# Zero products in TensorE's opening gaps, the constants' load between x's two loads, one output product and one head's transposes moved in a three-stage fp32 block on eight Trainium2 cores

## The chip, the cores and the metric

The kernel runs on the 8 cores of one Trainium2 chip, one program for all, with no traffic between them. A run's time is the device time of the slowest core, in microseconds (us). Several runs of the same kernel are summed up by their median.

## What is computed

x has shape (2, 1024, 256). Three residual stages follow one another: half a feed-forward block, attention, half a feed-forward block with the same weights.

```python
x = x + 0.5 * ffn(layernorm(x))
x = x + attn(layernorm(x))
x = x + 0.5 * ffn(layernorm(x))

def ffn(y):
    y = fwht(y * SU_ug) / 64
    h = silu(y @ W_gate.T * (Wscale_ug[1024:] * 64)) * (y @ W_up.T * (Wscale_ug[:1024] * 64))
    h = fwht(h * SU_dp) / 64
    return h @ W_down.T * (Wscale_dp * 64)

def attn(y):                      # 16 heads of 128
    q, k, v = y @ Wq.T, y @ Wk.T, y @ Wv.T
    s = clip(q k^T / sqrt(128), -1024, 1024) + alibi_and_causal_mask
    return softmax(s) v, projected by Wo
```

## The kernel before

Four cores share one row of the batch. Each computes the first feed-forward block for all 1024 tokens of its row, and attention and the last block for its own 256 tokens. Most products are split into three (`mm3`, lines 69 to 71): both operands are kept as a high part (written by ScalarE, ACT) and a low part (written by VectorE, DVE), and high x high, high x low and low x high are accumulated on TensorE (PE).

The order of the work is one list, `SCHEDULE`, written out by hand by `schedule()`. Each of the five engines walks through it and issues what it has to do for each step; semaphores alone hold an engine back. A step that stands earlier in the list is therefore earlier on every engine that has a part in it, and on SyncE's queue (SP), which issues nearly all loads: a `weight` step issues the load of the weight three places further on in the list of weights, once GpSimd (POOL) has split the weight of this step.

The places around the change:

- **The opening.** `warm_up` is three products of 128x512 zeros on TensorE (L1347). SP loads x's first two tiles (`xs`, first L1031), x's next two, then three parts of the gate and up weights (`raw_ug`), the down weights (`raw_dn`) and the rest; ScalarE's queue loads `small`, which holds the identity, the Hadamard matrix and the scale vectors (L1435). When x is there, VectorE takes its statistics (`ln1_stats`, L492), GpSimd the reciprocal root, VectorE normalizes (`ln1_apply`, L536), TensorE transposes (`ln1_turn`, L549), ScalarE and VectorE split (L558, L569), TensorE multiplies by the Hadamard matrix (`had1`, L612), and the result is split again (L620, L626) and goes into the gate and up products (`up_gate`, L69 to L71 with `ffn_y_t`). This is done for tiles 0 and 1 apart. VectorE's sums of `raw_dn` (`dn_sum`, L1616) stand ahead of the second tile's last split (L626).
- **Between the first block and attention.** `ln2_turn` 1 transposes the last 512 tokens (L549), after which ScalarE copies the core's own tokens (`near_bias`, L1551) and splits the keys (L558). `q_items` (L1258) and `a_items` (L1252) make queries and then queries times Wk for the first heads. `turn` u transposes the softmax rows of unit u (L1183), ScalarE takes the high part (L1515) and VectorE the low one (L1702). A unit is a group of four heads ("quad") by one of eight groups of query tokens; `turn` 1 belongs to unit 1.
- **The last two quads.** In a quad, step `g` 0 to 7 has ever longer rows of scores, so the small ones give TensorE little work beside VectorE's and ScalarE's. `out` is the product with Wo of one pair of heads (`bank<-w_split,q_t` or `z_t`, 12 products of 128x256 into bank 6), `mix` is probabilities times values. `scores` and `bias` (L1670, L1687) make and mask the scores, `exp` (L1496) and `norm` (L1798, L1114) the softmax. `weight o 4` (Wo of pair 4) can be split only when `out` 3 has used the same slot.
- SP's read of the second feed-forward block's weights, 2 MB (`q_abs<-w_dn_spill`, L1073), is issued at the step `scores` of quad 3's second unit, after two loads of Wv (`raw_qk`).

`bank_user_before`, `steps` and the tables behind them are worked out of `SCHEDULE`; the semaphores' targets follow the new order by themselves.

Of the kernel before, what the change touches and what calls it, by code (L numbers as in the profile page):

```python
# [29 lines left out]
P = 128  # L30
# [13 lines left out]
QUADS = H // QUAD  # L44
# [52 lines left out]
def schedule():  # L97

    out = []
    add = lambda *step: out.append(step)  # L100
# [23 lines left out]
    add("ln1_apply", 0)  # L124
    add("ln1_stats", 1)
    add("ln1_turn", 0)
    add("ug_hi", 0)
    add("ln1_apply", 1)
    add("ug_lo", 0)
    add("had1", 0)  # L130
    add("ln1_turn", 1)
    add("up_gate", 0, 0)
    add("ug_hi", 1)
    add("ug_lo", 1)
# [105 lines left out]
    add("ln2_apply", 3)  # L240
    add("bias", 2)
    add("ln2_turn", 1)
    add("bias", 3)
    q_items(0, 0, 1)
    q_items(0, 1, 1)
    add("turn", 1)
    add("exp", 2)
    add("norm", 2)
    a_items(0, 0, 1)
# [7 lines left out]
    for u in range(HG, UNITS):  # L257
        quad, g = divmod(u, KT)
        before, after = 2 * (quad - 1), 2 * (quad + 1)
        if quad > 1 and g == 0:  # L260
            add("mix", quad - 1, 0, 0)
        if quad > 1 and g == (1 if quad == QUADS - 1 else 0):
            add("mix", quad - 1, 0, 1)
        add("scores", u)
        if u == HG:
            add("turn", 3)
        add("bias", u)
        if u == HG:
            add("weight", "k", 2)
        if u == KT:  # L270
            add("mix", 0, 0, 1)
        if u >= HG + LAG:
            add("turn", u - LAG)

        if quad > 0:
            if g == 5:
                add("item", "z", quad - 1, before, None)
                add("weight", "v", before + 1)
            if g == 6:
                if quad < QUADS - 1:  # L280
                    add("out", before)
                    add("weight", "o", before + 1)
                add("item", "z", quad - 1, before + 1, None)
                if quad < QUADS - 1:
                    add("weight", "v", before + 2)
            if g == 7 and quad < QUADS - 1:
                add("out", before + 1)
                add("weight", "o", before + 2)

        if quad == 0:  # L290
            if g == 4:
                q_items(1, 2, None)
                add("weight", "q", 3)
                add("mix", 0, 0, 0)
            if g == 5:
                a_items(1, 2, None)
                q_items(1, 3, None)
            if g == 6:
                a_items(1, 3, None)
        elif quad < QUADS - 1:  # L300
            if g == 0:
                q_items(quad + 1, after, None)
            if g == 1:
                a_items(quad + 1, after, None)
                q_items(quad + 1, after + 1, None)
            if g == 2:
                a_items(quad + 1, after + 1, None)
        add("exp", u)

        if quad > 0 and g in (3, 4):  # L310
            add("mix", quad - 1, 1, g - 3)
        add("norm", u)

        weights = []
        if u in QUAD2_WEIGHTS:
            weights += QUAD2_WEIGHTS[u]
        if 0 < quad < QUADS - 2 and g in (3, 4):
            weights += [(kind, 2 * (quad + 2) + g - 3) for kind in "qk"]
        if quad == QUADS - 1 and g in (1, 2):
            weights += [("o", PAIRS - 3)] if g == 1 else [("o", PAIRS - 1), ("o", PAIRS - 2)]  # L320
        for w in weights:
            add("weight", *w)
        if u == HG + 2:
            add("value", 1)
        if quad > 0 and g == 0:
            add("next_bias", quad)
        if quad < QUADS - 1 and g == 5:
            add("near_bias", quad + 1)
# [59 lines left out]


SCHEDULE = schedule()  # L390


# [376 lines left out]
def build(nc, x, ug, dn, ws_dp, wq, wk, wv, wo, c_small, c_bias, out):  # L769
    spill = nc.dram_tensor("w_dn_spill", [P, 2 * JC * D], F32).ap()  # L770
    whole = ExitStack()
    with whole:
# [3 lines left out]
        bank = [b[:, :] for b in psum]  # L776


        small = sb("small", [P, 2 * P + NV])
# [16 lines left out]
        own_x = sb("own_x", [P, QT, D])  # L796
# [42 lines left out]
        with ExitStack() as first:  # L839
            fb = lambda n, shape, dt=F32: first.enter_context(nc.sbuf_tensor(n, shape, dt))  # L840
            xs, y1 = fb("xs", [P, KT, D]), fb("y1", [P, TT, D])
# [174 lines left out]
        @block.sync  # L1016
        def _(sp):
            w_views = {"q": wq, "k": wk, "v": wv, "o": wo}

            def load_weight(n):  # L1020
                if n >= RAW:
                    sp.wait_ge(w_lo, n - RAW + 1)
                kind, pair = WEIGHTS[n]
                sp.dma_start(w_raw[:, n % RAW, :], w_views[kind][pair])\
                    .then_inc(w_in[n % RAW], 16)

            def load_ug(j):
                sp.dma_start(raw_ug[:, j, :], ug[j]).then_inc(ug_in[j], 16)

            for n in range(2):  # L1030
                sp.dma_start(xs[:, 2 * n:2 * n + 2, :], x[n]).then_inc(x_in[n], 16)  # L1031
            for n in range(3):
                load_ug(n)
            sp.dma_start(raw_dn[:, :, :], dn).then_inc(dn_in, 16)
            for j in range(3, JC):
                load_ug(j)
            sp.dma_start(ws_rows[:, :], ws_dp).then_inc(ws_in, 16)
            for n in range(2, 4):
                sp.dma_start(xs[:, 2 * n:2 * n + 2, :], x[n]).then_inc(x_in[n], 16)
            sp.dma_start(bias[:, :], c_bias).then_inc(bias_in, 16)  # L1040

            for kind, *a in SCHEDULE:
                if kind == "fold_lo" and a[0] == JC // 2 - 1:
                    sp.wait_ge(fold_lo, len(FOLDS))
                    sp.dma_start(spill, w_dn.bitcast(F32).rearrange("p a j o -> p (a j o)"))\
                        .then_inc(spilled, 16)
                elif kind == "first_weights":
                    sp.wait_ge(fold_lo, len(FOLDS))
                    sp.wait_ge(ug_lo, JC)
                    for pair in range(RAW_PAIRS):  # L1050
                        for kind in "qk":
                            sp.dma_start(raw_split(kind, pair), w_views[kind][pair])\
                                .then_inc(raw_w_in[kind, pair], 16)
                    for n in range(RAW):
                        load_weight(n)
                elif kind == "weight" and WEIGHTS.index(tuple(a)) + RAW < len(WEIGHTS):
                    load_weight(WEIGHTS.index(tuple(a)) + RAW)
                elif kind == "finish" and a[1] == 1:
                    sp.wait_ge(x1_done, 2 * (a[0] + 1))
                    for i in range(HG):  # L1060
                        sp.dma_start(own_x[i * OWN:(i + 1) * OWN, a[0], :], xs[0:OWN, a[0] * HG + i, :])\
                            .then_inc(own_in, 16)
                elif kind == "scores" and a[0] == 2 * KT:
                    sp.wait_ge(ffn1.up_done, G * JC)
                    for j in range(ALONE):
                        sp.dma_start(raw_ug2[:, j, :, :, :].rearrange("p k c n -> p (k c n)"), ug[j]).then_inc(ug2_in, 16)
                elif kind == "scores" and a[0] == (QUADS - 1) * KT + 1:
                    sp.wait_ge(item_done, item_no("q", QUADS - 1, PAIRS - 2, None) + 1)
                    for k in range(2):
                        sp.dma_start(raw_qk[:, k, :], wv[PAIRS - 2 + k]).then_inc(late_v_in, 16)  # L1070
                    sp.wait_ge(s_done, last_score(QUADS - 2))
                    sp.wait_ge(spilled, 16)
                    sp.dma_start(w_dn2.bitcast(F32).rearrange("p a j o -> p (a j o)"), spill)\  # L1073
                        .then_inc(dn2_in, 16)
                elif kind == "finish2":
                    sp.wait_ge(y_out, a[0] + 1)
                    sp.dma_start(out[a[0] * P:(a[0] + 1) * P, :], out_sb[:, a[0], :]).then_inc(out_done, 16)
            sp.wait_ge(out_done, 16 * QT)
            sp.wait_ge(spilled, 16)
# [53 lines left out]
        def _(pe):  # L1133
# [208 lines left out]
            def warm_up():  # L1342

                pe.wait_ge(zeros_set, 1)
                zeros = own_x[:, :, :].rearrange("p t d -> p (t d)")
                for _ in range(WARM_UP):
                    nc.tensor.matmul(bank[0], zeros[:, 0:P], zeros, start=True, stop=True)  # L1347

            def fold(k):
                pe.wait_ge(dn_paired, 2 * (k + 1))  # L1350
# [8 lines left out]
            for kind, *a in SCHEDULE:  # L1359
                if kind == "warm_up":  # L1360
                    warm_up()
                elif kind == "dn_fold":
                    fold(*a)
                elif kind == "ln1_turn":
# [67 lines left out]

        @block.scalar
        def _(act):
            act.dma_start(small[:, :], c_small).then_inc(small_in, 16)  # L1435
            act.wait_ge(halves_set, 1)
            nc.scalar.activation(scrap[:, :], minus_half[:, :], ACT.Silu)

# [445 lines left out]
```

## Time and profile before

| | |
|---|---|
| median of 3 runs | 289.51 us (289.05 to 290.07) |
| the profiled execution, its own time | 290.57 us |
| span of its slowest core (core 3), first to last instruction | 288.8 us |
| spans of the 8 cores | 285.2 to 288.8 us |
| TensorE's matmuls busy | 277.7 us, 96% of the span, 1762 instructions |
| VectorE, ScalarE, GpSimd busy | 181.5 us, 145.2 us, 73.5 us |
| chain that ended last, by engine | PE 88%, DVE 6%, DMA 2%, ACT 1%, issue 1% |

The profiled execution is 1.8 us longer than the span of its slowest core. A row of the trace reads: start and busy time in us, engine, line of the kernel, operation, output<-input, shape, how many; in brackets the idle time of the engine just before it and what ended it. The matmul counts in rows are of hardware instructions: one fp32 product of this kernel is two of them, one transpose or one fp32r product is one. The granted clock (PEclk) is the share of TensorE's full 2.4 GHz: 1.00 is 2.4 GHz and 0.50 is 1.2 GHz. Each core's times count from its own first instruction.

### The profile page before, as it was taken

What the parts mean: (1) busy time and instruction counts of PE and PEld (TensorE: products, weight loads), DVE (VectorE), ACT (ScalarE), POOL (GpSimd) and SP (SyncE); (2) the same over time, 40 slices, a digit from 0 to 9 for tenths busy, and PEclk for the clock granted to TensorE, in tenths of its full rate; (3) what the DMA queues carried; (4) which work ended last, traced back from release to release, by engine and by line L of the source; (5) the groups of instructions that cost most, each with busy time, mean ns of one, the idle gap of its engine ahead of it and who ended that gap; (6) DMA issues with size and microseconds to landing.
All of it is one profiled execution on the core that took longest, in us unless ns stands there. A gap on an engine that the chain in (4) does not pass through costs nothing.

```text
span 288.8 us, 4844 instructions; the slowest of 8 cores (285.2 to 288.8 us)
## 1 busy us (share of the span) xinstructions
PE 277.7 (96%) x1762; PEld 247.6 (86%) x1762; DVE 181.5 (63%) x451; ACT 145.2 (50%) x328; POOL 73.5 (25%) x87
## 2 busy tenths in 40 slices
PE   7599999999999989999999999999999999999996
PEld 2498788888889779989889899889978899989995
DVE  2779997575434876888548658446684476423563
ACT  2446454337525185688445667225673265333541
POOL 0100002024200326584048531115644132000000
PEclk9689999999999999999999999999999999999999
DMA  6970000971100003141023350001293000000001
GB/s 164 281 247 2 1 0 28 273 264 39 36 0 2 18 3 93 52 111 39 2 73 100 85 180 1 2 0 36 75 284 155 0 1 2 0 2 0 0 2 36
DMA packets 8470, 19.45 MB, mean 67 GB/s; under 512 B 1024, under 2 KB 1792, under 8 KB 8064
## 3 DMA queue, kind: packets, MB, share of 16 engines
q1 hardware_dynamic: 8304, 19.01, 21.8%
q10 hardware_dynamic: 144, 0.14, 0.7%
q8 instruction: 14, 0.23, 0.3%
q14 instruction: 8, 0.07, 0.1%
HBM read 16.53 MB, written 2.36 MB: 65 GB/s over the span
## 4 chain that ended last, share of the span: by engine, by line
PE 88%; DVE 6%; DMA 2%; ACT 1%; issue 1%; POOL 0%; DVEq 0%; ACTq 0%; POOLq 0%
PE bank L69 24%; PE bank L71 24%; PE bank L70 24%; PE bank L1183 5%; PE bank L720 2%; DMA xs<-in_x 2%; PE bank L612 2%; PE bank L1258 1%; PE bank L1312 1%; PE bank L1355 1%; PE bank L1199 1%; PE bank L549 1%; DVE prob L1687 1%; DVE p_t L1702 1%; DVE ln_stats L492 1%
## 5 line engine op out<-in xcount | busy, mean ns | idle before, releaser
L1114 POOL TENSOR_SCALAR prob<-prob,inv_sum 128x128 f32<-128x128 f32 (+7 forms) x32 | 23.9, 747 | 89.4 <-DVE inv_sum L1798 89.3
L1108 POOL TENSOR_TENSOR w_split<-w_raw,w_split 128x512 fp32r<-128x512 f32 x26 | 33.4, 1292 | 22.4 <-ACT w_split L1469 22.4
L69 PE MATMUL bank<-keys,q_abs 128*128 128x512 f32 (+2 forms) x88 | 31.6, 359 | 0.3 <-DVE q_abs L1660 0.3
L71 PE MATMUL bank<-keys,q_abs 128*128 128x512 f32 (+2 forms) x88 | 30.7, 349 | 0.0
L70 PE MATMUL bank<-keys,q_abs 128*128 128x512 f32 (+2 forms) x88 | 30.6, 348 | 0.0
L1515 ACT ACTIVATE p_t<-bank 128x384 fp32r<-128x384 f32 (+3 forms) x48 | 21.4, 473 | 17.6 <-PE bank L1183 17.6
L69 PE MATMUL bank<-p_t,value 128*128 128x512 f32 (+2 forms) x80 | 30.0, 374 | 0.2 <-DVE p_t L1702 0.2
L1496 ACT ACTIVATE prob<-prob,minus_max 128x128 f32<-128x128 f32 (+7 forms) x32 | 24.8, 775 | 8.9 <-DVE minus_max L1687 8.8
L71 PE MATMUL bank<-p_t,value 128*128 128x512 f32 (+2 forms) x80 | 28.9, 361 | 0.0
L70 PE MATMUL bank<-p_t,value 128*128 128x512 f32 (+2 forms) x80 | 28.8, 360 | 0.0
L69 PE MATMUL bank<-ffn_y_t,w_ug 128*128 128x512 f32 (+1 forms) x72 | 28.0, 389 | 0.2 <-DVE ffn_y_t L626 0.2
L1702 DVE TENSOR_TENSOR p_t<-bank,p_t 128x384 fp32r<-128x384 f32 (+3 forms) x48 | 24.1, 529 | 6.2 <-ACT p_t L1515 6.2
L70 PE MATMUL bank<-ffn_y_t,w_ug 128*128 128x512 f32 (+1 forms) x72 | 27.0, 376 | 0.0
L71 PE MATMUL bank<-ffn_y_t,w_ug 128*128 128x512 f32 (+1 forms) x72 | 27.0, 375 | 0.0
L1670 DVE TENSOR_SCALAR bank<-bank 128x512 f32<-128x512 f32 (+3 forms) x48 | 25.8, 556 | 1.3 <-PE bank L71 1.1
L1709 DVE TENSOR_TENSOR mixed<-bank,mixed 128x512 fp32r<-128x512 f32 x12 | 8.3, 691 | 24.8 <-ACT mixed L1524 24.8
L1183 PE MATMUL bank<-small,prob 128*128 128x128 f32 x144 | 21.1, 273 | 1.0 <-DVE p_t L1702 0.7
L1183 PEld LDWEIGHTS bank<-small,prob 128*128 128x128 f32 x144 | 16.8, 141 | 2.9 <-issue 1.5
L69 PEld LDWEIGHTS bank<-keys,q_abs 128*128 128x128 f32 x88 | 16.6, 189 | 1.9 <-DVE q_abs L1660 0.5
L506 POOL TENSOR_TENSOR ln_rstd<-ln_var,minus_half 128x2 f32<-128x2 f32 (+1 forms) x10 | 6.8, 679 | 44.4 <-DVE ln_var L499 44.4
L657 DVE SCALAR_TENSOR_TENSOR ffn_hid<-bank,small,ffn_silu 128x512 f32<-128x512 f32 x16 | 12.0, 749 | 9.7 <-PE bank L71 7.8
L71 PEld LDWEIGHTS bank<-keys,q_abs 128*128 128x128 f32 x88 | 16.5, 188 | 1.8
(175 smaller groups left out, 734.8 us busy)
## 6 DMA issues: line engine op xcount, KB each, us to landing
raw_ug<-in_ug SPq DMA_DIRECT2D x12, 256.0 KB, 6.3
w_dn_spill<-q_abs SPq DMA_DIRECT2D x1, 2048.0 KB, 9.8
w_raw<-in_wo SPq DMA_DIRECT2D x8, 256.0 KB, 3.1
q_abs<-w_dn_spill SPq DMA_DIRECT2D x1, 2048.0 KB, 10.1
w_raw<-in_wv SPq DMA_DIRECT2D x6, 256.0 KB, 3.6
w_raw<-in_wq SPq DMA_DIRECT2D x6, 256.0 KB, 2.6
w_raw<-in_wk SPq DMA_DIRECT2D x6, 256.0 KB, 2.7
xs<-in_x SPq DMA_DIRECT2D x4, 256.0 KB, 8.3
```

What stands on the lines that cost most here:

```text
L69: nc.tensor.matmul(out, lhs[HI], rhs[HI], start=start, stop=False, **kw)
L70: nc.tensor.matmul(out, lhs[HI], rhs[LO], start=False, stop=False, **kw)
L71: return nc.tensor.matmul(out, lhs[LO], rhs[HI], start=False, stop=stop, **kw)
L657: nc.vector.scalar_tensor_tensor(self.hid[:, n % 2, :], self.up_ps[n % 2][:, 0:self.tokens], self.vec[:, j:j + 1], self.silu[:, n % 2, :], ...
L1108: nc.gpsimd.tensor_tensor(split(*a, LO), w_raw[:, n % RAW, :], split(*a, HI).bitcast(F32), ALU.subtract).then_inc(w_lo, 1)
L1114: nc.gpsimd.tensor_scalar(row, row, inv_sum[:, u % KT:u % KT + 1], 1.0, ALU.mult, ALU.mult)\
L1183: last = nc.tensor.transpose(turn_bank(k)[:, i * P:(i + 1) * P], prob[:, u % PROBS, t * P:(t + 1) * P], ident[:, :])
L1496: nc.scalar.activation(row, row, ACT.Exp, scale=-1.0, bias=minus_max[:, g:g + 1], accum_out=row_sum[:, g:g + 1]).then_inc(exp_done, 1)
L1515: nc.scalar.activation(turned_place(u, n, HI)[:, tiles, :], turned[:, tiles, :], ACT.Copy)\
L1670: nc.vector.tensor_scalar(ps, ps, CLIP, -CLIP, ALU.min, ALU.max).then_inc(clip_done, 1)
L1702: nc.vector.tensor_tensor(turned_place(u, n, LO)[:, tiles, :], turned[:, tiles, :], turned_place(u, n, HI)[:, tiles, :].bitcast(F32), ALU. ...
L1709: nc.vector.tensor_tensor(mixed[:, LO, c, cols], bank[4 + c], mixed[:, HI, c, cols].bitcast(F32), ALU.subtract).then_inc(mix_lo, 1)
```

## The change

1. After `warm_up`, four products of 128x128 zeros (`keep_warm`); after `ln1_turn` 0 six; after `ln1_turn` 1 four. All go to bank 1, which the first gate product of the second unit writes only later, and nothing reads them.
2. `small` is loaded by SP between x's first and second load, no longer by ScalarE's queue.
3. `turn` 1 stands right behind `ln2_turn` 1 instead of behind the query items.
4. `out` 3 with `weight o 4` stands in quad 3's unit with g = 2 instead of quad 2's with g = 7.

```diff
     add("ln1_turn", 0)
+    add("keep_warm", 6)
...
     add("ln1_turn", 1)
+    add("keep_warm", 4)
...
     add("ln2_turn", 1)
+    add("turn", 1)
     add("bias", 3)
     q_items(0, 0, 1)
     q_items(0, 1, 1)
-    add("turn", 1)
...
+        late_out = quad == QUADS - 1 and g == 2
+        if late_out:
+            add("out", before - 1)
...
-            if g == 7 and quad < QUADS - 1:
+            if g == 7 and quad < QUADS - 2:
                 add("out", before + 1)
                 add("weight", "o", before + 2)
+            if late_out:
+                add("weight", "o", before)
...
-            for n in range(2):
-                sp.dma_start(xs[:, 2 * n:2 * n + 2, :], x[n]).then_inc(x_in[n], 16)
+            sp.dma_start(xs[:, 0:2, :], x[0]).then_inc(x_in[0], 16)
+            sp.dma_start(small[:, :], c_small).then_inc(small_in, 16)
+            sp.dma_start(xs[:, 2:4, :], x[1]).then_inc(x_in[1], 16)
...
+                keep_warm(4)
+
+            def keep_warm(products):
+
+                zeros = own_x[:, :, :].rearrange("p t d -> p (t d)")
+                for _ in range(products):
+                    nc.tensor.matmul(bank[1][:, 0:P], zeros[:, 0:P], zeros[:, 0:P], start=True, stop=True)
...
         def _(act):
-            act.dma_start(small[:, :], c_small).then_inc(small_in, 16)
```

**TensorE at the opening**, before and after (`own_x` is the zeros, `small,y` the transposes, `signed,had` the Hadamard products, `ffn_y_t,w_ug` the first gate product):

```order
L1347 MATMUL bank<-own_x 128x512 x3
L549 MATMUL bank<-small,y 128x128 x4
L612 MATMUL bank<-signed,had 128x256 x8
L549 MATMUL bank<-small,y 128x128 x4
L69 MATMUL bank<-ffn_y_t,w_ug 128x256
```

```order
L1355 MATMUL bank<-own_x 128x512 x3
L1362 MATMUL bank<-own_x 128x128 x4
L556 MATMUL bank<-small,y 128x128 x4
L1362 MATMUL bank<-own_x 128x128 x6
L619 MATMUL bank<-signed,had 128x256 x8
L556 MATMUL bank<-small,y 128x128 x4
L1362 MATMUL bank<-own_x 128x128 x4
L69 MATMUL bank<-ffn_y_t,w_ug 128x256
```

Three groups of zero products now stand in TensorE's order, each ahead of real work that must wait for them.

**SP's queue in the last two quads**, before and after (`w_raw` is a staging slot for a weight, `raw_qk` takes the last two pairs' Wv, `w_dn_spill` is the 2 MB read):

```order
L1066 DMA raw_ug<-in_ug 128x512 x4
L1024 DMA w_raw<-in_wo 128x512 x4
L1070 DMA raw_qk<-in_wv 128x512 x2
L1073 DMA q_abs<-w_dn_spill 128x4096
L1024 DMA w_raw<-in_wv 128x512
```

```order
L1074 DMA raw_ug<-in_ug 128x512 x4
L1031 DMA w_raw<-in_wo 128x512 x3
L1078 DMA raw_qk<-in_wv 128x512 x2
L1081 DMA q_abs<-w_dn_spill 128x4096
L1031 DMA w_raw<-in_wo 128x512
L1031 DMA w_raw<-in_wv 128x512
```

The last load of Wo (pair 6) moved behind the 2 MB read, and the read no longer stands behind that load's wait for a free slot.

**ScalarE in quad 3**, units 26 and 27 (`w_split<-w_raw` x2 are the weights of pairs 7 and 6, `prob` the exponentials, `p_t` the turned rows), before and after:

```order
L1515 ACTIVATE p_t<-bank 128x3x128
L1496 ACTIVATE prob,row_sum<-prob,minus_max 128x384
L1469 ACTIVATE w_split<-w_raw 128x512 x2
L1515 ACTIVATE p_t<-bank 128x128
L1496 ACTIVATE prob,row_sum<-prob,minus_max 128x512
L1524 ACTIVATE mixed<-bank 128x512
```

```order
L1531 ACTIVATE p_t<-bank 128x3x128
L1485 ACTIVATE w_split<-w_raw 128x512
L1512 ACTIVATE prob,row_sum<-prob,minus_max 128x384
L1485 ACTIVATE w_split<-w_raw 128x512 x2
L1531 ACTIVATE p_t<-bank 128x128
L1512 ACTIVATE prob,row_sum<-prob,minus_max 128x512
```

The split of Wo's pair 4 now stands ahead of the 384-wide row; before, it stood in quad 2's last unit.

## Rows read from the trace of the kernel before

**Rows 1.** Spans and mean granted clock of two cores.
```profile
core 0: 285.4 us, clock 1.000
core 3: 288.8 us, clock 0.988
```
**Rows 2.** The fold's products (L1355) on core 0, then core 3.
```profile
L1355 PE MATMUL bank<-sum_dn,small x8: 590/592/592, 32.3 to 42.4; 128*128 128x512 f32 x8
...
L1355 PE MATMUL bank<-sum_dn,small x8: 590/592/592, 35.7 to 45.8; 128*128 128x512 f32 x8
```
**Rows 3.** Timeline of core 3, the opening, TensorE and what starts it.
```profile
1.44 5.14 PE L1347 MATMUL bank<-own_x 128*128 128x512 f32 x6 [1.44 <-DVE own_x L1730]
...
6.09 0.75 DVE L492 BATCH_NORM_STATS2 ln_stats<-xs 128x6 f32<-128x256 f32 x2 [4.70 <-DMA xs<-in_x]
...
9.11 0.71 PE L549 MATMUL bank<-small,y 128*128 128x128 f32 x4 [2.52 <-DVE y L536]
...
10.85 2.04 PE L612 MATMUL bank<-signed,had 128*128 128x256 f32 x8 [1.02 <-DVE signed L569]
...
13.92 0.55 PE L69 MATMUL bank<-ffn_y_t,w_ug 128*128 128x256 f32 x1 [0.17 <-DVE ffn_y_t L626]
```
**Rows 4.** Timeline of core 0, the same stretch.
```profile
1.44 4.28 PE L1347 MATMUL bank<-own_x 128*128 128x512 f32 x6 [1.44 <-DVE own_x L1730]
...
3.84 0.75 DVE L492 BATCH_NORM_STATS2 ln_stats<-xs 128x6 f32<-128x256 f32 x2 [2.45 <-DMA xs<-in_x]
...
6.86 0.63 PE L549 MATMUL bank<-small,y 128*128 128x128 f32 x4 [1.14 <-DVE y L536]
...
8.60 1.19 PE L612 MATMUL bank<-signed,had 128*128 128x256 f32 x8 [1.11 <-DVE signed L569]
...
9.62 0.60 PE L549 MATMUL bank<-small,y 128*128 128x128 f32 x4
...
10.90 0.36 PE L69 MATMUL bank<-ffn_y_t,w_ug 128*128 128x256 f32 x1 [0.68 <-DVE ffn_y_t L626]
...
13.36 1.30 DVE L1616 TENSOR_TENSOR sum_dn<-raw_dn 128x512 f32<-128x512 f32 x2 [1.14 <-DMA raw_dn<-in_dn]
...
15.47 0.36 PE L69 MATMUL bank<-ffn_y_t,w_ug 128*128 128x256 f32 x1 [0.53 <-DVE ffn_y_t L626]
```
**Rows 5.** Windows of core 3: length, TensorE busy, granted clock, DMA share, GB/s.
```profile
9.70:13.10 3.40, 2.38 (x11) 0.50 0.94 278
```
**Rows 6.** Issues of DMAs over the whole kernel: KB each, us to landing.
```profile
small<-in_c_small ACTq DMA_DIRECT2D x1, 141.0 KB, 5.5
```
**Rows 7.** Timeline of core 3, queries and scores between the first block and attention.
```profile
101.95 2.02 PE L1258 MATMUL bank<-near_bias,raw_qk 128*128 128x128 f32 x16 [0.63 <-ACT near_bias L1551]
...
103.53 0.69 DVE L1670 TENSOR_SCALAR bank<-bank 128x512 f32<-128x512 f32 x1
...
107.04 0.44 PE L69 MATMUL bank<-keys,q_abs 128*128 128x384 f32 x1 [0.28 <-DVE q_abs L1660]
```
**Rows 8.** Timeline of core 3, end of quad 2 and start of quad 3, TensorE.
```profile
204.60 0.36 PE L69 MATMUL bank<-w_split,q_t 128*128 128x256 f32 x1
...
206.11 0.39 PE L69 MATMUL bank<-p_t,value 128*128 128x512 f32 x1
...
214.08 1.06 PE L1183 MATMUL bank<-small,prob 128*128 128x128 f32 x8 [0.55 <-DVE p_t L1702]
...
216.96 0.47 PE L69 MATMUL bank<-p_t,value 128*128 128x512 f32 x1 [0.16 <-DVE p_t L1702]
```
**Rows 9.** Timeline of core 3, the weights of quad 3 and ScalarE.
```profile
215.00 1.30 POOL L1108 TENSOR_TENSOR w_split<-w_raw,w_split 128x512 fp32r<-128x512 f32 x1
...
216.40 1.14 ACT L1469 ACTIVATE w_split<-w_raw 128x512 fp32r<-128x512 f32 x2
...
221.83 0.60 ACT L1524 ACTIVATE mixed<-bank 128x512 fp32r<-128x512 f32 x1 [2.65 <-PE bank L1199]
```
**Rows 10.** DMA issues of core 3 from 196 to 222 us: KB, us to landing.
```profile
q_abs<-w_dn_spill SPq DMA_DIRECT2D x1, 2048.0 KB, 10.1
...
w_raw<-in_wv SPq DMA_DIRECT2D x1, 256.0 KB, 4.2
```

More of the change, by code:

```diff
@@ L1361, in _ @@
                     warm_up()
+                elif kind == "keep_warm":
+                    keep_warm(*a)
                 elif kind == "dn_fold":
```

## The prediction, written before the changed kernel was run

> **What bounds the kernel now.** I first read the spans of the cores: core 3, which sets the time, takes 288.8 us and core 0 takes 285.4 [rows 1]. All cores run the same program on the same amount of data, so the question is where 3.4 us arise. The same product, the first of the fold, starts at 32.3 us on core 0 and at 35.7 on core 3 [rows 2]: all of the difference is there by 32 us, and 253 us later it is still 3.4. From then on TensorE works without a break that matters, and every core runs the same rigid chain. So the slowest core is the one with the slowest opening, and what is saved in the rigid part is saved by all cores.
>
> The opening of the two cores differs in two ways. First, x arrives late: its statistics start at 6.09 us on core 3 and at 3.84 on core 0 [rows 3, 4], 2.25 us apart. Second, the clock: core 3 runs at half clock (0.50, the lower level of 1.2 GHz) from 9.7 to 13.1 [rows 5], after TensorE had waited 2.52 us for the normalized x between its zero products and its first transposes [rows 3]. Core 0 waited 1.14 us at that place and kept the full clock, 1.000 over its whole span [rows 1, 4]. The eight Hadamard products show the price: 2.04 us on core 3, 1.19 on core 0.
>
> What would core 3 take at full clock? Core 0 needs 10.90 - 3.84 = 7.06 us from x to the first gate product and 15.47 - 10.90 = 4.57 to the first product of the second tile, of which 0.53 is a wait: VectorE stands 1.14 us for the down weights ahead of the split it needs [rows 4]. Without that, 4.04. The rest of core 0's span is 285.4 - 15.47 = 269.9. A core whose x comes at 6.09 would be late enough to find the down weights there, and take 6.09 + 7.06 + 4.04 + 269.9 = 287.1. Core 3 takes 288.8, so **the half clock costs it 1.7 us**.
>
> **The change, part by part.**
>
> *Zero products.* One 128x128 fp32 product costs 2.02 / 8 = 0.25 us by the eight query products (16 instructions) with their latency, 0.23 in a stream, at full clock [rows 7]; at half clock I take twice that. Four behind the warm-up are 0.9 us: core 3's gap of 2.52 shrinks to 1.6. Core 0's gap of 1.14 swallows them. A core whose warm-up ends as late as core 3's, 6.58, but whose x comes as early as core 0's, pays about 0.7, and is still over a microsecond ahead of the late core: no cost. Six behind the first transposes are 1.4 us, where core 0 is idle for 8.60 - 7.49 = 1.11, plus some 0.2 of the modelled end of the transposes: they fit to 0.1. Four behind the second transposes are 0.9, and there 10.90 - 9.62 - 0.43 (four transposes' streaming, half of an fp32 product each) = 0.85 is free [rows 4]. I take +0.1 for both together, bounded by 0 and 0.4. In return TensorE has real gaps nowhere but ahead of the first transposes. If that keeps the clock, core 3 gains the 1.7.
>
> The Trainium skill ("TensorE: Matmul & The Clock Gate", "Why this matters for your kernels") warns only of gaps between bursts of matmuls that are longer than any of this opening. By that rule core 3 should have kept its clock, and the zero products would gain nothing; the trace disagrees, since the clock fell after a gap of 2.52 us.
>
> *`small` behind x's first half.* Today it shares the DMA engines with x: 141 KB [rows 6] beside x's 256 KB, and both land together. Alone, x's first part can come earlier by at most the share of `small`, 141/397 = 36%, of the time its bytes flow, about 1.3 us on core 0 and 3.4 on core 3 if I take everything after 1.8 to 2.5 us: 0.4 to 1.2. It may also be 0, if what delays a core is not the bytes. I take 0.3. x's second half and the weights are issued one issue slot (0.4 us) later. The second half's statistics come 2.8 us after the first's on VectorE, so that is hidden; if it were not, it would cost at most those 0.4. `small` itself is needed only by the transposes, 3.0 us after x. The down weights have the same bytes ahead of them as before: the floor of the early cores, core 0's 285.4, stays.
>
> *`turn` 1.* TensorE waits 0.63 us for the own tokens ahead of the query products, and two transposes (0.2 us) now fall into this gap. But the next thing TensorE waits for is the split of the queries on VectorE, at 107.04, and VectorE has been busy without a break since 103.53 [rows 7]. The low part of the turn (one of the same operations) stays on VectorE, only earlier. It is a reordering within the bounding stretch: 0. Bounds: a gain of the 0.28 wait, a loss of 0.4 if ScalarE's copy, now ahead of the raw queries, holds them up.
>
> *`out` 3.* Its 12 products take 206.11 - 204.60 = 1.5 us at the end of quad 2, where TensorE is the bound. They move to just ahead of the eight transposes at 214.08, for which TensorE waits 0.55 us, and 0.16 more is waited at 216.96 [rows 8]; each wait is seen from a modelled end, so the true hole is some 0.15 larger. Everything between is drawn ahead by up to 1.5 us as far as VectorE and ScalarE follow, and then 1.5 us of products give them time to catch up. At best both holes go: 1.0. At worst the earlier turns wait for the splits and nothing is won: 0. I take 0.7, the two waits as shown.
>
> What hangs on it: `weight o 4` moves with it on ScalarE and GpSimd, one operation each, and the load of pair 6's Wo now waits for the split of pair 5 (GpSimd, 215.0 to 216.3) and stands behind the 2 MB read. The load that was there in the trace landed in 4.2 us [rows 10]. So the new one would land by 220.5, while ScalarE wants it at about 217 [rows 9] and stands still. ScalarE's next work that TensorE waits for is the copy of the mix at 221.83, with 2.65 us idle before it; 1.8 us of work lies between. All in all it fits with nothing to spare, and the read itself starts earlier now, as SP need not wait for the freed slot first. Priced at 0; the wait behind it would be TensorE's for the turned rows and mixes, several products later.
>
> **Sum**, against the profiled execution (290.57 us, 1.8 over its slowest span): -1.7 (clock) + 0.1 (zero products) - 0.3 (x) - 0 (`turn` 1) - 0.7 (`out` 3) = -2.6, so 288.0. The median of the runs, 289.51, is 1.1 below that execution, as its slowest core had a better opening. I take half of this to be an earlier x, which stays, and half a smaller loss of clock, which the change would have taken anyway: 288.0 - 0.5 = **287.5 us**. The floor is the early core: 285.4 + 1.8 - 0.7 = 286.5, less some luck of 0.2: 286.3.
>
> **Rivals.**
> 1. *The clock still falls on the late core.* The gap ahead of its first transposes remains 1.6 us. Core 3 then loses about as much as before: the zero products run at half clock in front of its Hadamard products, but TensorE is then busy throughout and may regain the clock sooner. For it: core 3's gap is only partly filled. Against: core 0's 1.14 did no harm. Time: 289.51 - 0.3 - 0.7 = 288.5, to 289.0.
> 2. *`out` 3 wins nothing*, as splits pace the start of quad 3: 287.5 + 0.7 = 288.2. For it: ScalarE and VectorE have work through most of it. Against: two visible holes.
> 3. *Slower: zero products at half clock.* On the core that decides, ten of them lie between x's transposes and the first gate product. With the clock gone at the first transposes, six cost 2.7 us where 1.02 is idle, and four cost 1.8 where 0.17 is [rows 3]: +3.3 us. With the 1.0 won elsewhere, 289.5 + 3.3 - 1.0 = 291.8. It decides as soon as the clock stays at 0.50 through both groups. Against: TensorE works without gaps in between, which is when core 3's clock came back before.
> 4. *Gaps of this kind are harmless*, as the rule of the Trainium skill above has it, and something else lowered the clock, so that only `out` 3 and x's share count. From the rows the time is that of rival 1, 288.5, with which I count it.
>
> **Chances.** Forecast 0.63, rival 1 with 4 0.20, rival 2 0.09, rival 3 0.05, the rest 0.03 other. A measurement can tell about 0.3% from no change, 0.87 us, so faster is under 288.64. Forecast and rival 2 lie there, and half of rival 1: **faster 0.81, same 0.12, slower 0.07**. The range runs from the floor, 286.3, to the worse end of rivals 1 and 2, 288.8.
>
> **What would show it.** All eight cores at a granted clock of 1.00 or close to it up to 17 us; the slowest span 286 to 286.5; Hadamard products of 1.2 us on every core; first gate product about 7.1 us after x; x's statistics earlier by some tenths. In quad 3 no wait of 0.55 at the eight transposes, and a distance from the first score of quad 3 to the end that is shorter by 0.7 than the row before, after allowing for the moved 1.5. The forecast is wrong if a late core still shows 0.50 there, if the fold's first product still lies 3 us apart between cores, or if ScalarE's wait for Wo of pair 6 turns up as a wait of TensorE behind 221 us.

## The result and the profile after

The changed kernel takes **288.34 us** (median of 14 runs, 287.62 to 288.99), the kernel before 289.62 us beside it (13 runs): ratio 0.9964, 95% interval 0.9947 to 0.9980. It is faster by 0.4%, 1.0 us by the ratio and 1.3 by the medians, where 289.51 - 287.5 = 2.0 were forecast. The profiled execution takes 288.64 us, with a slowest span of 285.8. Four executions of 305 us and more, in which cores of one die ran at a clearly lower clock than the others, three of the kernel before and one of an experiment, are left out of every median here.

All cores now have the full clock, and their spans lie within 1.5 us, where they lay within 3.6. The view of spans and granted clocks of the changed kernel, against [rows 1]:

```profile
core 0: 284.7 us, clock 1.000
core 1: 285.1 us, clock 1.000
core 2: 285.0 us, clock 1.000
core 3: 284.3 us, clock 1.000
...
core 6: 285.8 us, clock 1.000
```

The slowest span is 285.8, just under the 286 to 286.5 that the prediction looked for, and 3.0 us shorter than core 3's 288.8. The time of the execution fell by only 290.57 - 288.64 = 1.9 us. So 1.1 us came back outside the span, that is, in the part of an execution's time that its slowest core's span does not cover: 1.8 us lay there before, and 2.8 now. That is the first thing to follow.

The opening of core 6, the slowest now, in its timeline (it answers to [rows 3, 4]):

```profile
3.97 0.75 DVE L499 BATCH_NORM_STATS2 ln_stats<-xs 128x6 f32<-128x256 f32 x2 [2.58 <-DMA xs<-in_x]
...
6.99 0.63 PE L556 MATMUL bank<-small,y 128*128 128x128 f32 x4
...
7.41 0.75 DVE L499 BATCH_NORM_STATS2 ln_stats<-xs 128x6 f32<-128x256 f32 x2 [0.57 <-DMA xs<-in_x]
...
9.21 1.19 PE L619 MATMUL bank<-signed,had 128*128 128x256 f32 x8 [0.25 <-DVE signed L576]
...
14.19 1.29 DVE L1632 TENSOR_TENSOR sum_dn<-raw_dn 128x512 f32<-128x512 f32 x2 [1.33 <-DMA raw_dn<-in_dn]
...
15.40 0.74 DVE L633 TENSOR_TENSOR ffn_y_t<-bank,ffn_y_t 128x256 fp32r<-128x256 f32 x2
...
16.29 0.36 PE L69 MATMUL bank<-ffn_y_t,w_ug 128*128 128x256 f32 x1 [0.65 <-DVE ffn_y_t L633]
```

Read it from the top. x is there at 3.97. The transposes start without a wait, the Hadamard products wait 0.25 us and take 1.19, the time of the full clock. What is late next are the down weights: VectorE stands 1.33 us for them at 14.19, with the split that TensorE needs queued behind, and TensorE waits 0.65 us for that split at 16.29. In front, x's second half is waited for 0.57 us, which the prediction had called hidden. Core 6 is the only one of the eight whose TensorE waits at that split.

Core 1 shows what the first four zero products do where the warm-up ends late:

```profile
1.44 5.49 PE L1355 MATMUL bank<-own_x 128*128 128x512 f32 x6 [1.44 <-DVE own_x L1746]
...
3.69 0.75 DVE L499 BATCH_NORM_STATS2 ln_stats<-xs 128x6 f32<-128x256 f32 x2 [2.31 <-DMA xs<-in_x]
...
6.72 1.31 PE L1362 MATMUL bank<-own_x 128*128 128x128 f32 x8
...
7.87 0.60 PE L556 MATMUL bank<-small,y 128*128 128x128 f32 x4
```

x came at 3.69, so by core 0's distance [rows 4], 3.02 us from statistics to transposes, the transposes could have started at 6.71. The warm-up and the four zero products behind it occupy TensorE until 7.87, 1.16 us later.

Between the first block and attention (core 6, timeline; against [rows 7]):

```profile
99.45 2.02 PE L1266 MATMUL bank<-near_bias,raw_qk 128*128 128x128 f32 x16 [0.41 <-ACT near_bias L1567]
...
104.34 0.45 PE L69 MATMUL bank<-keys,q_abs 128*128 128x384 f32 x1
```

The wait of 0.63 is 0.41 now, and the one of 0.28 is gone.

In the last two quads (core 6, timeline; against [rows 8, 9]):

```profile
204.66 0.84 PE L1191 MATMUL bank<-small,prob 128*128 128x128 f32 x6 [0.20 <-DVE p_t L1718]
...
211.12 1.03 PE L1191 MATMUL bank<-small,prob 128*128 128x128 f32 x8
...
213.97 0.47 PE L69 MATMUL bank<-p_t,value 128*128 128x512 f32 x1 [0.16 <-DVE p_t L1718]
...
215.28 0.63 ACT L1485 ACTIVATE w_split<-w_raw 128x512 fp32r<-128x512 f32 x1 [0.75 <-DMA w_raw<-in_wo]
...
218.84 0.60 ACT L1540 ACTIVATE mixed<-bank 128x512 fp32r<-128x512 f32 x1 [2.06 <-PE bank L1207]
```

The wait of 0.55 at the eight transposes is gone. One of 0.20 has appeared at six transposes that stand earlier, and the 0.16 is still there. ScalarE waits 0.75 us for pair 6's Wo, behind the 2 MB read. It then has 2.06 us idle ahead of the next copy, and TensorE's rows from 214 to 222 us show no wait.

### The profile page after: what moved, and what is told of

Same layout as the page of the kernel before. It is cut to its first block, busy times and chain, and to the rows that moved or that the text cites. A ratio compares the mean times of both kernels' runs of the same rounds, so it can differ in the third digit from the quotient of the medians.

```text
span 285.8 us, 4900 instructions; the slowest of 8 cores (284.3 to 285.8 us)
## 1 busy us (share of the span) xinstructions
PE 278.1 (97%) x1790; PEld 248.7 (87%) x1790; DVE 181.1 (63%) x451; ACT 144.4 (51%) x328; POOL 73.7 (26%) x87
## 4 chain that ended last, share of the span: by engine, by line
PE 85%; DVE 6%; DMA 4%; issue 1%; ACT 1%; SPq 1%; POOL 0%; DVEq 0%
PE bank L69 24%; PE bank L71 23%; PE bank L70 23%; PE bank L1191 5%; DMA raw_dn<-in_dn 4%; PE bank L727 2%; DVE prob L1703 1%; PE bank L1320 1%; PE bank L1370 1%; PE bank L1207 1%; DVE p_t L1718 1%; PE bank L556 1%; PE bank L619 1%; PE bank L1346 1%; PE bank L1266 1%
## 5 line engine op out<-in xcount | busy, mean ns | idle before, releaser
L69 PE MATMUL bank<-ffn_y_t,w_ug 128*128 128x512 f32 (+1 forms) x72 | 27.5, 382 | 0.6 <-DVE ffn_y_t L633 0.6
L71 PE MATMUL bank<-ffn_y_t,w_ug 128*128 128x512 f32 (+1 forms) x72 | 26.6, 369 | 0.0
L70 PE MATMUL bank<-ffn_y_t,w_ug 128*128 128x512 f32 (+1 forms) x72 | 26.6, 369 | 0.0
```

The source lines that it names most:

```text
L69: nc.tensor.matmul(out, lhs[HI], rhs[HI], start=start, stop=False, **kw)
L70: nc.tensor.matmul(out, lhs[HI], rhs[LO], start=False, stop=False, **kw)
L71: return nc.tensor.matmul(out, lhs[LO], rhs[HI], start=False, stop=stop, **kw)
```

## The experiments

The first four kernels ran on one chip, the last four on another. Every run also lists the span of each core, so that two numbers can be told apart: the slowest span, and the time outside it.

| kernel | median us (runs) | ratio (95%) | median slowest span | time outside it, mean |
|---|---|---|---|---|
| the kernel before, beside the first four | 289.69 (22) | - | 287.70 | 2.05 |
| the kernel before, once more | 289.62 (11) | 1.0000 (0.9984 to 1.0016) | 287.60 | 2.14 |
| zero products alone | 288.23 (6) | 0.9952 (0.9937 to 0.9967) | 285.90 | 2.37 |
| `small` alone | 288.12 (5) | 0.9949 (0.9935 to 0.9963) | 286.00 | 2.13 |
| `turn` 1 and `out` 3 alone | 288.81 (11) | 0.9975 (0.9957 to 0.9993) | 287.00 | 2.05 |
| the kernel before, beside the last four | 289.51 (18) | - | 287.50 | 2.06 |
| the changed kernel again | 288.22 (11) | 0.9954 (0.9936 to 0.9971) | 285.40 | 2.70 |
| without the first four zero products | 287.52 (6) | 0.9936 (0.9915 to 0.9957) | 285.35 | 2.15 |
| down weights' sums later | 288.10 (8) | 0.9950 (0.9932 to 0.9968) | 285.25 | 2.65 |
| both of these | 287.43 (6) | 0.9925 (0.9901 to 0.9948) | 285.15 | 2.17 |

In the changed kernel's first 14 runs the two numbers are 285.50 and 2.80.

**The kernel before, unchanged.** No edit.

> The kernel before, unchanged, so that each of its runs comes with the spans and clocks of its cores. Theory (what a run takes beyond its slowest span is not fixed: it is small when one core is far behind the others, since a core whose x comes late by its own clock has then started early, and it is 2.2 to 3.4 us when all cores are equal, as in the changed kernel): the slowest spans scatter from 286.5 to 289, time minus slowest span falls as the slowest span grows, from about 2.8 to 1.8. Rival (the profiled execution of before was merely a bad one): time minus slowest span is about 1.8 throughout or scatters without regard to the span, and the typical slowest span is 287 or less. Both: time the same as before, ratio 1.000.

The time outside the span is 1.98 to 2.35 us in its 11 runs, wherever the slowest span lies between 286.4 and 288.5. The theory that the changed kernel's 2.8 is the flip side of more even spans (a core that gets x late had started early, so a long span goes with a short remainder) asks for a strong falling relation. The correlation in the three sets of runs of the kernel before is -0.03, -0.07 and -0.22. And the last kernel of the table, whose cores lie closest together (0.75 us between fastest and slowest on average), has 2.17. That theory fell. The remainder goes with the program, not with how even the cores are.

**Zero products alone.** The kernel before with

```diff
     add("ln1_turn", 0)
+    add("keep_warm", 6)
...
     add("ln1_turn", 1)
+    add("keep_warm", 4)
...
+                keep_warm(4)
```

> The kernel before with the fourteen zero products alone. Theory: granted clock 1.00 on nearly all cores, slowest span down by 1 to 1.7 us against before, but time down by only 0.4 to 0.8 us (ratio 0.997 to 0.9985), since the cores that lost their clock were those with late x and an early start. Rival (spans carry over one to one): time down by 1.2 us or more, ratio 0.996 or less. Second rival (the early cores lose what the late ones gain): ratio 1.000 or above.

The slowest span falls by 1.7 to 1.8 us, from 287.6 or 287.7 to 285.9, the size that the prediction had given the clock, and in all six runs every core is at a granted clock of 0.998 or more. In windows of core 5 (length, then busy TensorE, weight load, VectorE, ScalarE, GpSimd, granted clock, DMA share, GB/s), which answer to [rows 5]:

```profile
9.70:13.10 3.40, 3.40 (x32) 3.40 (x30) 3.40 (x9) 2.11 (x6) 0.12 (x1) 1.00 0.97 280
```

TensorE is busy for all 3.40 us at 1.00, where core 3 was at 0.50. Filled gaps keep the clock, with x still as late as before (its statistics start at 4.47 us on average over the eight cores, 4.46 in the kernel before). The Trainium skill ("TensorE: Matmul & The Clock Gate", "Why this matters for your kernels") warns only of gaps between matmul bursts longer than any of this opening; by it these products would win nothing. The runs disagree, by 1.7 us of the slowest span. The median falls by 1.5, since the time outside the span rose to 2.37 on average, with 2.99 in one run and 2.15 to 2.38 in the other five.

**`small` alone.** The kernel before with

```diff
-            for n in range(2):
-                sp.dma_start(xs[:, 2 * n:2 * n + 2, :], x[n]).then_inc(x_in[n], 16)
+            sp.dma_start(xs[:, 0:2, :], x[0]).then_inc(x_in[0], 16)
+            sp.dma_start(small[:, :], c_small).then_inc(small_in, 16)
+            sp.dma_start(xs[:, 2:4, :], x[1]).then_inc(x_in[1], 16)
...
-            act.dma_start(small[:, :], c_small).then_inc(small_in, 16)
```

> The kernel before with only the load of the constants moved between x's two loads. If the load took room from x: x's statistics start at 3.6 to 4.0 us on every core instead of 3.7 to 6.1, and the clock falls on fewer cores; time down by 0.3 to 0.8 us. If x's lateness was no matter of those bytes: statistics scatter as before up to 5 or 6 us, ratio 1.000.

This alone wins 1.5 us, where the prediction's term was 0.3. x's statistics start at 3.73 to 6.09 us (mean 4.49) on the 32 profiled cores of kernels that load `small` on ScalarE's queue, and at 3.34 to 4.14 (mean 3.73) on 48 cores of those that load it on SP's queue behind x's first half. It is the late x that disappears, and with it most of the loss of clock, though not all. Core 1 of this kernel (spans and clock, timeline of TensorE, and a window as above):

```profile
core 1: 285.9 us, clock 0.994
```

```profile
6.73 0.63 PE L549 MATMUL bank<-small,y 128*128 128x128 f32 x4 [0.18 <-DVE y L536]
8.87 1.58 PE L612 MATMUL bank<-signed,had 128*128 128x256 f32 x8 [1.51 <-DVE signed L569]
10.24 1.05 PE L549 MATMUL bank<-small,y 128*128 128x128 f32 x4
```

```profile
9.70:13.10 3.40, 3.23 (x16) 2.86 (x16) 3.26 (x8) 2.19 (x5) 0.00 (x0) 0.54 1.05 299
```

Its transposes waited 0.18 us only, its Hadamard products 1.51, and from 9.7 to 13.1 the granted clock is 0.54. So the gap of 2.52 ahead of the transposes, which the prediction had pointed at, isn't the only one that counts: this core lost the clock without it. Nor does the size of single gaps decide: core 2 of this execution lost it with waits of 0.73 and 1.10 us at these two places (mean clock 0.994), core 3 kept it with 0.96 and 1.11 (1.000). On average 1.6 cores of a run have a mean clock of 0.992 to 0.994 here and none 0.988; in the kernel before 3.5 and 1.4.

**`turn` 1 and `out` 3 alone.** The kernel before with

```diff
     add("ln2_turn", 1)
+    add("turn", 1)
...
-    add("turn", 1)
...
+        late_out = quad == QUADS - 1 and g == 2
+        if late_out:
+            add("out", before - 1)
...
-            if g == 7 and quad < QUADS - 1:
+            if g == 7 and quad < QUADS - 2:
...
+            if late_out:
+                add("weight", "o", before)
```

> The kernel before with only turn 1 and out 3 moved. These lie in the stretch that every core runs alike, so spans and time should go down together: by 0.57 us by the comparison of the two traces (0.22 for turn 1, 0.35 for out 3), ratio 0.998. If they don't carry over to the time: ratio 1.000. The forecast had 0.7, all of it from out 3.

The slowest span falls by 0.7 us and the time by 0.7 by the ratio, 0.9 by the medians, with the time outside the span unchanged. The clock is still uneven, as it should be:

```profile
core 3: 287.2 us, clock 0.988
...
core 5: 286.1 us, clock 0.994
```

The cleaner measure is the rigid part, from the fold's first product [rows 2] to the end of TensorE's last product. It takes 250.25 to 250.46 us on the 16 cores of the two profiles of the kernel before, 249.76 to 249.94 on the eight cores of this one, and 249.76 to 249.90 on the 16 of the two profiles of the changed kernel: 0.53 less on average. Of it 0.2 are there by the scores of [rows 7] (71.3 us behind the fold's first product before, 71.1 after), so belong to `turn` 1, and the other 0.35 or so come behind, so belong to `out` 3.

**The changed kernel again**, beside the next three, without an edit.

> The changed kernel, unchanged, beside the kernel before and with the spans of both. What is asked is where the saving goes between span and time. Theory (the time around the span belongs to the occasion of the measurement, not to the kernel): time minus slowest span is the same for both kernels here, about 2.1 us as on the four kernels just run; slowest span 285.5 against 287.6, so time 287.6 and ratio 0.993. Rival (it belongs to the changed kernel, whose cores are all alike): time minus slowest span is 2.8 for the changed kernel and 2.1 for the one before; time 288.3, ratio 0.9955.

It repeats the result: 2.70 us outside the span (2.04 to 3.55). In the record of the DMA queues behind the last instruction of a core there is one difference. Core 3, from 283 us to the end of the record, and below it core 2:

```profile
q8 instruction: 1, 0.02, 1.7%
q14 instruction: 1, 0.01, 0.5%
```

```profile
q14 instruction: 1, 0.01, 0.5%
```

On core 3 a packet of q8 (16 KB of instructions) is read 2.2 us after the core's last instruction; on core 2 none is. The profile page of the changed kernel counts 14 such packets inside the span (`q8 instruction: 14, 0.23`), so this is a fifteenth. It is there on 9 of the 32 profiled cores of the three kernels with all 14 zero products (zero products alone, the changed kernel twice, sums later: four executions), read 1.8 to 2.3 us after the last instruction. The trace's record of the clock goes on for 2.97 to 3.57 us after the last instruction on the eight of them that have one, and for 2.02 to 2.55 on the 66 other cores that have one. The packet is on none of the 48 profiled cores of the kernels with no or ten zero products.

**Without the first four zero products.** The changed kernel with

```diff
-                keep_warm(4)
```

> The changed kernel without the four zero products behind the warm-up; the six and the four stay. Theory: once x comes at 3.5 to 4.0 us on every core, there is next to no gap there, and the four push the first transposes back by up to 1.1 us on cores whose warm-up ends late. Without them the transposes start 3.0 us after x's statistics or at 7.0, first gate product at 10.8 to 11.3 instead of 10.9 to 11.9; slowest span down by 0.3 to 0.8 us, no core below full clock. Rival (the four are what keeps the clock): some cores show 0.50 behind the transposes and the slowest span rises to 286 or more.

The time falls by 0.7 us, to 287.52, and the slowest span by 0.05 only: the gain is outside the span, 2.15 in place of 2.70. By the ratios to the kernel before it is 0.5 us, and their intervals overlap; the time outside the span separates the two kernels clearly, with 2.05 to 2.25 in all six runs here and over 2.9 in six of the eleven there. The record behind the end, core 4 from 283 us, has no q8 packet:

```profile
q14 instruction: 1, 0.01, 0.4%
```

And all cores keep a clock of 0.998 or more in all six runs. Core 1, to be read against the same core of the changed kernel above:

```profile
6.73 0.63 PE L556 MATMUL bank<-small,y 128*128 128x128 f32 x4 [0.15 <-DVE y L543]
...
7.40 0.75 DVE L499 BATCH_NORM_STATS2 ln_stats<-xs 128x6 f32<-128x256 f32 x2 [0.81 <-DMA xs<-in_x]
...
9.20 1.19 PE L619 MATMUL bank<-signed,had 128*128 128x256 f32 x8 [0.50 <-DVE signed L576]
```

The transposes come 1.14 us earlier, the Hadamard products 0.37 (9.20 against 9.57), and the slowest span hardly moves, since the cores then meet at the down weights: seven of the eight are held up there, and core 4, the slowest at 285.9 us, waits 0.83 us:

```profile
16.01 0.36 PE L69 MATMUL bank<-ffn_y_t,w_ug 128*128 128x256 f32 x1 [0.83 <-DVE ffn_y_t L633]
```

So the four products, with `small` moved, no longer buy clock, cost little in the opening, and cost 0.55 us behind the end.

**Down weights' sums later.** The changed kernel with VectorE's two sums behind the second tile's split:

```diff
+    add("had1", 1)
     add("dn_sum", 0)
     add("dn_sum", 1)
-    add("had1", 1)
```

> The changed kernel with VectorE's two sums of the down weights behind the second tile's split instead of ahead of it. Theory: the slowest core of the changed kernel's profile waits there for the down weights (sums from 14.2 us, split at 15.4, gate product at 16.3); without that wait the gate product comes 3.9 us after the first one on every core, 15.5 to 15.8; slowest span down by 0.2 to 0.5 us. Rival: the sums then make the weights' splits or the first units of the feed-forward late, and nothing is won or up to 0.5 lost.

Core 6, timeline of VectorE:

```profile
14.54 0.76 DVE L633 TENSOR_TENSOR ffn_y_t<-bank,ffn_y_t 128x256 fp32r<-128x256 f32 x2 [1.52 <-ACT ffn_y_t L627]
...
15.22 1.28 DVE L1632 TENSOR_TENSOR sum_dn<-raw_dn 128x512 f32<-128x512 f32 x2
```

The split now goes ahead, and on every core the second tile's first gate product comes 3.87 to 3.88 us after the first tile's, where core 6 of the changed kernel needed 16.29 - 11.62 = 4.67 (its first stood at 11.62). Yet the slowest span falls by 0.15 only. One reason is that only some cores had waited at the down weights, five of the 16 in the two profiles of the changed kernel, where the second tile's first gate product comes 4.1 us or more after the first tile's. The other is behind TensorE's last product, where the last result is written out. These are its row and the span of core 4, first in the changed kernel, then here:

```profile
282.02 0.28 PE L71 MATMUL bank<-q_abs,hid_t 128*128 128x256 f32 x1
...
core 4: 285.0 us, clock 1.000
```

```profile
281.50 0.28 PE L71 MATMUL bank<-q_abs,hid_t 128*128 128x256 f32 x1
...
core 4: 284.9 us, clock 1.000
```

The product ends 0.52 us earlier, the core only 0.1. From the fold to the last product nothing changed (249.85 us on average over the cores here, 249.83 in the changed kernel once more, 249.80 in its first profile), but from there to the core's end it takes 3.03, 2.93 and 2.75 us. So part of what is won in the opening is lost in this last wait, and since it differs between two profiles of the same kernel too, how much of that is the edit's doing is open. The time outside the span stays at 2.65.

**Both.** The last two edits together.

> Both edits: no first four, sums of the down weights late. Theory: the first gate product at 10.8 to 11.3 and the second tile's 3.9 us later, slowest span 284.5 to 284.8, 0.8 to 1.0 us under the changed kernel. If only one of the two bounds was there, it equals that kernel.

287.43 us (286.73 to 287.51), the lowest median of all: 2.1 us under the kernel before and 0.8 under the change, with 2.17 us outside the span. Nearly all of the 0.8 comes from dropping four products of zeros. The slowest span, 285.15, stays above the 284.5 to 284.8 that were expected: here the last wait, behind TensorE's last product, takes 3.13 us on average over the cores.

## Why the prediction was right or wrong

The clock was what the slowest core lost, as the prediction said, and the typical slowest span went from 287.6 to 285.5 us, 2.1 less. The forecast, 287.5, was 285.7 with 1.8 added. **The step that failed is that 1.8.** It was taken from one execution and kept for the changed kernel without a reason. It measures 2.1 in the kernel before (51 runs in the table, none above 2.35) and 2.8 in the changed one. So 0.7 us of the gain of 2.1 was lost outside the span, and with it the time is 285.5 + 2.8 = 288.3 in place of 287.5.

That the span itself came within 0.2 us of the forecast is in part luck. From the typical 287.6 down to 285.7, the forecast had 0.7 from the rigid part and left 1.2 for the opening. Measured are 0.5 and about 1.6: one term was too large, the other too small, by nearly the same amount.

What loses the 0.7: shown is that the remainder goes back to 2.15 when the first four products (16 TensorE instructions with their weight loads) are dropped and nothing else is. Shown too is that the late q8 packet and the long record go together, core by core. That the reading of that packet is what holds the end of the execution back is inferred, and so is that it hangs on the number of TensorE's instructions: 1790 matmuls with it, 1782 and 1762 without. The same number of instructions with the zero products elsewhere wasn't tried, so place and number are not told apart. Their number can't be all of it: zero products alone have the same 1790 matmuls, but show the packet on one core of the profile and a mean of 2.37 only, the changed kernel 2.7 to 2.8. Why is open as well.

By the prediction's steps:

- *Clock, -1.7.* Zero products alone take 1.7 to 1.8 off the slowest span, with x as late as before, and all cores keep a clock of 0.998 or more. The gap ahead of the transposes alone doesn't decide it, as core 1 with `small` alone shows. That the sizes agree is not a test of the 1.7, which was worked out for a core slower than the typical slowest by 1.2 us.
- *x, -0.3.* Far too small: alone it wins 1.5 us. The bounds of 0.4 to 1.2 were for the arrival of x and left out that an earlier x also closes the gap that costs the clock. The two terms overlap: of the 2.1 us of the slowest span the rigid part has 0.5, so that the opening wins about 1.6 in all, no more than either edit alone (1.8 and 1.7 of the slowest span). They should not have been added.
- *Zero products, +0.1, the first four free.* Six and four fit their gaps: on core 0 of the changed kernel once more the first gate product comes 10.79 - 3.72 = 7.07 us after x, 7.06 in [rows 4]. The first four push the transposes by up to 1.16 us on an early core. I had called that no cost because such a core was over a microsecond ahead of the late core. But there are no late cores any more, and what saves it is only the wait for the down weights. The time that they cost lies outside the span, where I hadn't looked.
- *x's second half hidden, down weights as before.* The second half is waited for 0.42 us (core 1), 0.57 (core 6) and 1.21 (core 4) by VectorE, and TensorE then waits 0.25 us (core 6) and 0.45 (core 4) for the splits ahead of the Hadamard products, about the 0.4 that was to be the worst case. The down weights hold up five of the 16 profiled cores of the changed kernel, as they did core 0 before, and seven of the eight once the first four products are gone.
- *`turn` 1, 0.* It wins 0.2, inside its bounds: the wait of 0.28 is gone, against the argument that this was a mere reordering.
- *`out` 3, -0.7.* It wins 0.35. The draw ahead lets TensorE reach six transposes 0.20 us too early, and the 0.16 stays, so of the 0.55 and 0.16 waited before 0.35 are won. Wo of pair 6 behind the 2 MB read cost nothing, as priced.
- *Rivals.* The clock falls on no core, which rules out the first and the third (zero products at half clock). The fourth, gaps that are harmless, falls with zero products alone, which keep the clock though x is as late as before. The second, no gain from `out` 3, is half true. The measured 288.3 lies next to the times that rivals 2 and 1 had given, 288.2 and 288.5, and neither mechanism made it.

## What to carry to other kernels

Forecast the time outside the span as a term of its own, from many runs and not from one profile: here 16 of the 3580 instructions on one engine cost 0.55 us outside the span. Two edits that mend the same loss are not to be added up. Before filling TensorE's gaps with zero products, bring the data forward that the gaps wait for, since one reordered load won as much as fourteen products (1.5 us each), and then drop each filler that the clock no longer needs. When the slowest core is mended, cost every edit against the next slowest: what was free on an early core is not any more.

## What the runs showed of the hardware

- A 141 KB load on a second queue, issued together with x's first half, delays x by 0.8 us on average (4.49 against 3.73) and spreads it over the cores from 3.73 to 6.09 us. Behind x's first half on the same queue, x's arrival spreads by 0.8 us only.
- TensorE's clock fell to its lower level, 1.2 GHz, on a core whose waits at the transposes and the Hadamard products were 0.18 and 1.51 us (granted clock 0.54 from 9.7 to 13.1 us), and stayed at 2.4 GHz on one with 1.14 and 1.11 [rows 1, 4].
- The loss of clock comes in steps here: over 176 core spans of the kernel before, 67 with a mean clock of 0.998 or more take 285.25 us on average, 78 with 0.992 to 0.994 take 286.45, and 31 with 0.988 take 287.80. None lies between.
- On 9 of 80 profiled cores a packet of 16 KB of instructions was read 1.8 to 2.3 us after the core's last instruction, and where the trace has a record of the clock it ends 2.97 to 3.57 us after that instruction on these cores, in place of 2.02 to 2.55.
- From the end of TensorE's last product to the core's end, where the last result is written out, it takes 2.71 to 3.20 us on the 80 profiled cores. Of the kernel before 15 of 16 cores lie under 2.85; with both last edits all lie at 3.00 or above.
